# Softmax instructions over two steps, and attention placed behind the QK projection, in a chunked cross-attention kernel

**Profiler page.** The page is one execution under the profiler, slowest core; times in us unless marked ns, Lnnn a source line. Parts: engine busy times, 40 slices in busy tenths (PEclk is TensorE's granted clock), DMA queues, the critical chain, the costliest instruction groups (busy, mean ns, idle before and its releaser), DMA issues.

```text
span 1128.5 us, 67619 instructions
## 1 busy us (share of the span) xinstructions
PE 1088.4 (96%) x29976; PEld 715.3 (63%) x29976; DVE 1034.6 (92%) x1906; ACT 852.1 (76%) x1482; POOL 882.6 (78%) x840
## 2 busy tenths in 40 slices
PE   6999999999999999999999999999999999999982
PEld 4666666666666666666666666666666666666651
DVE  4999999999999999999999999999999999999983
ACT  5777687777878778687787868778687787878764
POOL 2678788778778888788788778888788788778773
PEclk9999999999999999999999999999999999999987
DMA  4222243332423324243332434324243332423224
GB/s 131 69 70 87 81 137 100 118 114 86 151 85 120 115 97 144 80 136 103 117 121 80 143 88 125 115 97 144 79 136 103 114 120 85 152 84 119 87 70 150
DMA packets 66948, 122.86 MB, mean 109 GB/s; under 512 B 8288, under 2 KB 9312, under 8 KB 66656
## 3 DMA queue, kind: packets, MB, share of 16 engines
q1 hardware_dynamic: 66656, 118.52, 33.1%
HBM read 84.94 MB, written 33.55 MB: 105 GB/s over the span
## 4 chain that ended last, share of the span: by engine, by line
PE 93%; DVE 3%; issue 2%; ACT 1%; DMA 1%; POOL 0%; SPq 0%; ACTq 0%; DVEq 0%; POOLq 0%
PE ring_bank L692 42%; PE ring_bank L812 15%; PE t_bank L767 13%; PE o_bank L753 10%; PE s_bank L728 9%; PE s_bank L719 4%; DVE probs L607 1%; DMA w_rows<-in_L_xattn_W_in_dram 1%; ACT w_t L550 0%; DVE pt_lo L619 0%; DVE row_max L594 0%; DVE row_sum L600 0%; POOL z_sb L422 0%; DVE q_sb L587 0%; DVE stats L641 0%
## 5 line engine op out<-in xcount | busy, mean ns | idle before, releaser
L462 POOL TENSOR_TENSOR probs<-probs,row_inv 128x512 f32<-128x512 f32 x256 | 270.7, 1058 | 110.2 <-DVE row_inv L614 110.1
L507 ACT ACTIVATE pt_hi<-t_bank 128x512 f16<-128x512 f32 x256 | 154.6, 604 | 187.6 <-PE t_bank L767 187.6
L594 DVE TENSOR_REDUCE row_max<-s_bank 128x8 f32<-128x512 f32 x256 | 175.3, 685 | 49.4 <-PE s_bank L728 47.0
L428 POOL TENSOR_TENSOR v_sb<-v_whole,v_sb 128x512 f16<-128x512 f32 x128 | 148.4, 1159 | 70.2 <-ACT v_whole L501 68.7
L422 POOL TENSOR_TENSOR z_sb<-y_sb,x_sb 128x512 f32<-128x512 f32 x128 | 163.0, 1273 | 21.1 <-DVE y_sb L631 12.6
L607 DVE TENSOR_TENSOR probs<-s_bank,row_max 128x512 f32<-128x512 f32 x256 | 174.4, 681 | 0.0
L619 DVE TENSOR_TENSOR pt_lo<-t_bank,pt_hi 128x512 f16<-128x512 f32 x256 | 166.6, 651 | 8.1 <-ACT pt_hi L507 5.9
L767 PE MATMUL t_bank<-ident,probs 128*128 128x128 f32 x1024 | 168.9, 287 | 4.7 <-DVE pt_lo L619 3.0
L600 DVE TENSOR_REDUCE row_sum<-probs 128x8 f32<-128x512 f32 x256 | 173.0, 676 | 0.0
L454 POOL TENSOR_TENSOR ctx_lo<-ctx_raw,ctx_hi 128x512 f16<-128x512 f32 x127 | 145.6, 1168 | 30.5 <-ACT ctx_hi L475 30.3
L539 ACT ACTIVATE probs<-probs 128x512 f32<-128x512 f32 x256 | 162.7, 636 | 4.4 <-DVE probs L607 3.7
(11 more groups left out here) (62 smaller groups left out, 2147.8 us busy)
## 6 DMA issues: line engine op xcount, KB each, us to landing
ctx_raw<-in_ctx_dram SPq DMA_DIRECT2D x128, 256.0 KB, 3.1
x_sb<-in_x_dram SPq DMA_DIRECT2D x128, 256.0 KB, 3.1
mask<-in_mask_Bx1x_ff_dram SPq DMA_DIRECT2D x64, 256.0 KB, 3.2
out_dram<-w_rows SPq DMA_DIRECT2D x64, 256.0 KB, 2.4
out_dram<-w_t SPq DMA_DIRECT2D x64, 256.0 KB, 2.3
w_rows<-in_L_xattn_W_in_dram SPq DMA_DIRECT2D x3, 256.0 KB, 5.7
w_rows<-in_L_xattn_W_out_dram SPq DMA_DIRECT2D x1, 256.0 KB, 6.4
b_in_col<-in_L_xattn_b_in_dram SPq DMA_DIRECT2D x1, 3.0 KB, 5.1
```

The costliest lines, as they stand in the source:

```text
L462: pool.tensor_tensor(p3, p3, inv, ALU.mult).then_inc(normed, 1)
L594: dve.tensor_reduce(by_row(row_max[r % 2]), s_rows(r), AX.X, ALU.max).then_inc(max_done, 1)
```

**Timings so far.**

| what | value |
|---|---|
| median of 3 runs | 1131.5 us (1130.06 to 1132.67) |
| the profiled execution | 1130.24 us, its span 1128.5 us |
| TensorE matmul busy | 1088.4 us (96%) |
| VectorE busy | 1034.6 us (92%) |
| GpSimd busy | 882.6 us (78%) |
| ScalarE busy | 852.1 us (76%) |
| mean granted TensorE clock | 0.991 |
| chain that ended last, TensorE's share | 93% |

**Task.**

```python
def _chunk_attn(q, k, v, masks, W_in, b_in, W_out, b_out):   # N, C, T = 16, 256, 2048
    qh, kh, vh = proj(q, Wq, bq), proj(k, Wk, bk), proj(v, Wv, bv)   # (N, T/64, 64, 8, 32)
    scores = jnp.einsum('bnqhd,bnkhd->bnhqk', qh, kh) * scale
    scores = scores + jnp.where(km[:, :, None, None, :] > 0, 0.0, NEG)
    attn = jax.nn.softmax(scores, axis=-1)
    out = jnp.einsum('bnhqk,bnkhd->bnqhd', attn, vh).reshape(N, T, C)
    out = out @ W_out.T + b_out
    return out.transpose(0, 2, 1) * masks
out = _chunk_attn(ctx, ctx, ctx, masks, ...) + x
mu = jnp.mean(out, axis=2, keepdims=True)
var = jnp.mean(jnp.square(out - mu), axis=2, keepdims=True)
return (out - mu) * jax.lax.rsqrt(var + EPS)
```

**Change tried.** Row maximum, subtraction, sum, inverse (VectorE), exponential (ScalarE) and normalization (GpSimd) each become one instruction for two steps, issued once in two steps; `probs` becomes three buffers of two steps in place of four of one. On VectorE the subtraction now stands right behind the maximum (both in the even step), the inverse right behind the sum (both in the odd step). On TensorE, the odd step's attention moves behind the QK projection, and its transposes behind attention, ahead of the V projection; the even step keeps its order. The instructions of TensorE are the same ones.

```diff
+PAIRS = 3
-        row_max = [sb(f"row_max{i}", [P, 8], F32) for i in range(2)]
-        probs = [sb(f"probs{i}", [P, 4 * P], F32) for i in range(4)]
+        row_max = [sb(f"row_max{i}", [P, 16], F32) for i in range(2)]
+        probs = [sb(f"probs{i}", [P, 8 * P], F32) for i in range(PAIRS)]
...
+        def pair_of(at, lag=0):
+
+            r = scores_of(at, lag)
+            return None if r is None or r % 2 else r
...
-                r = scores_of(at, 1)
+                r = pair_of(at, 1)
...
-                    pool.tensor_tensor(p3, p3, inv, ALU.mult).then_inc(normed, 1)
+                    pool.tensor_tensor(by_row(probs_of(r)), by_row(probs_of(r)), inv, ALU.mult).then_inc(normed, 2)
...
-                    nc.scalar.activation(probs[r % 4][:, :], probs[r % 4][:, :], ACT.Exp, scale=1.0 / Q_GAIN).then_inc(exp_done, 1)
+                    nc.scalar.activation(probs_of(r)[:, :], probs_of(r)[:, :], ACT.Exp, scale=1.0 / Q_GAIN) \
+                        .then_inc(exp_done, 2)
...
-                r = scores_of(at)
+                r = pair_of(at)
                 if r is not None:
 
-                    wait(dve, at, scored, SB, r + 1)
-                    dve.tensor_reduce(by_row(row_max[r % 2]), s_rows(r), AX.X, ALU.max).then_inc(max_done, 1)
-                r = scores_of(at, 1)
+                    wait(dve, at, scored, SB, r + 2)
+                    dve.tensor_reduce(row_max[r // 2 % 2][:, :], by_row(s_bank), AX.X, ALU.max).then_inc(max_done, 2)
+
+                    wait(dve, at, max_done, SB, r + 2)
+                    wait(dve, at, turned, SB, r - 2 * PAIRS + 2)
+                    dve.tensor_tensor(by_row(probs_of(r)), by_row(s_bank),
+                                      row_max[r // 2 % 2][:, :].unsqueeze(2).to_broadcast([P, 16, CHUNK]),
+                                      ALU.subtract).then_inc(shifted, 2)
+                r = pair_of(at, 1)
                 if r is not None:
...
+                    wait(dve, at, exp_done, SB, r + 2)
+                    dve.tensor_reduce(row_sum[r // 2 % 2][:, :], by_row(probs_of(r)), AX.X, ALU.add).then_inc(sum_done, 2)
+
+                    wait(dve, at, sum_done, SB, r + 2)
+                    wait(dve, at, normed, SB, r - 2)
+                    dve.reciprocal(row_inv[r // 2 % 2][:, :], row_sum[r // 2 % 2][:, :]).then_inc(inv_done, 2)
...
+            def turn_probs(at):
+                r = scores_of(at, 3)
+                if r is not None:
+
+                    wait(pe, at, normed, SB, r + 1)
+                    wait(pe, at, pt_lo_done, SB, r)
...
+            def attend(at):
                 for r in (scores_of(at, 5), scores_of(at, 4)) if at.i % 2 else ():
...
                     ins.then_inc(scored, 2)
...
+                if at.i % 2 == 0:
+                    turn_probs(at)
...
                     if j in (1, 2):
                         turn_weights(j + 1)
+                attend(at)
+                if at.i % 2:
+                    turn_probs(at)
                 w = v_of(at)
```

More of the change, by code:

```diff
@@ L157, in build @@
         v_whole = sb("v_whole", [P, 2, C], F32)
-        row_max = [sb(f"row_max{i}", [P, 8], F32) for i in range(2)]
-        row_sum = [sb(f"row_sum{i}", [P, 8], F32) for i in range(2)]
-        row_inv = [sb(f"row_inv{i}", [P, 8], F32) for i in range(4)]
-        probs = [sb(f"probs{i}", [P, 4 * P], F32) for i in range(4)]
+        row_max = [sb(f"row_max{i}", [P, 16], F32) for i in range(2)]
+        row_sum = [sb(f"row_sum{i}", [P, 16], F32) for i in range(2)]
+        row_inv = [sb(f"row_inv{i}", [P, 16], F32) for i in range(2)]
+        probs = [sb(f"probs{i}", [P, 8 * P], F32) for i in range(PAIRS)]
         pt_hi = [sb(f"pt_hi{i}", [P, 4 * P], F16) for i in range(2)]
@@ L299, in o_tile, with probs_of, probs_block @@
             return half_of(o_bank, c)[:, (g * 2 + s) * CHUNK:(g * 2 + s + 1) * CHUNK]
[L301 to L305, removed]
         def by_row(tile):
-            return tile[:, :].rearrange("p (b a) -> p b a", b=2)
+            return tile[:, :].rearrange("p (a k) -> p a k", k=CHUNK)
+        def pair_of(at, lag=0):
+            r = scores_of(at, lag)
+            return None if r is None or r % 2 else r
+        def probs_of(r):
+            return probs[r // 2 % PAIRS]
+        def probs_block(r, k):
+            first = k // G * UNIT + r % 2 * (UNIT // 2) + k % G * P
+            return probs_of(r)[:, first:first + P]
         def v_part(w, part):
@@ L455, in step @@
                                            ctx_hi[v % 2][:, ci, :], ALU.subtract).then_inc(ctx_lo_done, 1)
-                r = scores_of(at, 1)
+                r = pair_of(at, 1)
                 if r is not None:
-                    wait(pool, at, inv_done, SB, r + 1)
-                    p3 = probs[r % 4][:, :].rearrange("p (a k) -> p a k", k=CHUNK)
-                    inv = row_inv[r % 4][:, :].unsqueeze(2).to_broadcast([P, 8, CHUNK])
-                    pool.tensor_tensor(p3, p3, inv, ALU.mult).then_inc(normed, 1)
+                    wait(pool, at, inv_done, SB, r + 2)
+                    inv = row_inv[r // 2 % 2][:, :].unsqueeze(2).to_broadcast([P, 16, CHUNK])
+                    pool.tensor_tensor(by_row(probs_of(r)), by_row(probs_of(r)), inv, ALU.mult).then_inc(normed, 2)
             all_steps(pool, step)
@@ L534, in step @@
                                              bias=q_bias[:, g:g + 1]).then_inc(qk_hi_done, 1)
-                r = scores_of(at)
+                r = pair_of(at)
                 if r is not None:
-                    wait(act, at, shifted, SB, r + 1)
-                    nc.scalar.activation(probs[r % 4][:, :], probs[r % 4][:, :], ACT.Exp, scale=1.0 / Q_GAIN).then_inc(exp_done, 1)
+                    wait(act, at, shifted, SB, r + 2)
+                    nc.scalar.activation(probs_of(r)[:, :], probs_of(r)[:, :], ACT.Exp, scale=1.0 / Q_GAIN) \
+                        .then_inc(exp_done, 2)
                 v = ctx_split_of(at)
@@ L589, in step @@
                        .then_inc(done, 1)
-                r = scores_of(at)
+                r = pair_of(at)
                 if r is not None:
-                    wait(dve, at, scored, SB, r + 1)
-                    dve.tensor_reduce(by_row(row_max[r % 2]), s_rows(r), AX.X, ALU.max).then_inc(max_done, 1)
-                r = scores_of(at, 1)
-                if r is not None:
-                    p3 = probs[r % 4][:, :].rearrange("p (a k) -> p a k", k=CHUNK)
-                    wait(dve, at, exp_done, SB, r + 1)
-                    dve.tensor_reduce(row_sum[r % 2][:, :], p3, AX.X, ALU.add).then_inc(sum_done, 1)
@@ L694, in project @@
                 return ins
+            def turn_probs(at):
[3 more added lines that the diff above has]
+                    wait(pe, at, pt_lo_done, SB, r)
+                    if r == 0:
+                        pe.wait_ge(y_bias_ready, 1)
+                    for k in range(4):
+                        ins = nc.tensor.transpose(t_bank[:, k * P:(k + 1) * P],
+                                                  probs_block(r, k), ident[:, :])
+                    ins.then_inc(turned, 1)
+            def attend(at):
+                for r in (scores_of(at, 5), scores_of(at, 4)) if at.i % 2 else ():
+                    if r is None:
+                        continue
+                    q, w = r % SU, r // 2
+                    wait(pe, at, pt_lo_done, SB, r + 1)
+                    if r == 0:
+                        wait(pe, at, q_lo_done, UB * G, 1)
+                    if r % 2 == 0:
+                        wait(pe, at, v_lo_done, SB // 2, w + 1)
+                        wait(pe, at, o_hi_done, SB // 2, w)
+                    for g in range(G):
+                        for turn in range(2):
+                            for k, (part, pt) in enumerate(((HI, pt_hi), (LO, pt_hi), (HI, pt_lo))):
+                                for quarter in range(4):
+                                    c, side, up = (quarter + turn) % 2, quarter // 2, quarter % 2
+                                    rows = slice(64 * c, 64 * c + 64)
+                                    head = slice(QUARTER * quarter, QUARTER * (quarter + 1))
+                                    pcol = (side * G + g) * P + CHUNK * up
+                                    ins = nc.tensor.matmul(
+                                        o_tile(c, g, r % 2)[head, :],
+                                        v_sb[w % VS][rows, r % 2, part, P * g + head.start:P * g + head.stop],
+                                        pt[r % 2][rows, pcol:pcol + CHUNK],
+                                        start=k == 0, stop=k == 2, tile_position=(64 * c, head.start))
+                    ins.then_inc(attended, 1)
             def step(at):
```

**Effect.** Run time went up by 6.9%.

The changed kernel takes 1207.8 us (median of 4 runs, 1206.65 to 1208.62) where the kernel before takes 1130.8 us beside it: the ratio is 1.0686, with a 95% interval from 1.0654 to 1.0718. It is 77 us slower, 0.6 us in each of the 128 pairs of steps.

What follows compares the result with a forecast made beforehand. TensorE was taken to bound the steady part; 1131.5 us less 1 us at the end, where VectorE is busiest, plus about 1 us for late copies gave 1131.5 us, range 1126.5 to 1140.

Steps and rivals of the forecast that it cites:

- The step that failed: On TensorE: no instruction removed, four tile-size changes in two steps as before; savings elsewhere off the path unless a wait forms.
- That TensorE bounds the steady part: From one score block to the next: TensorE busy for all 8.39 us at full clock, VectorE for 7.86 us.
- That attention's move restores its slack over `pt_lo`: Even step: attention, one QK projection (1.3 us) later, again has 0.3 to 0.6 us of slack; no TensorE wait.
- The saving on VectorE: Softmax on VectorE: fewer passes save about 0.4 us in two steps; after result waits some 0.25 us remains.
- The slower side that was named: Late odd transposes: 2.4 us to empty their bank; TensorE waiting 0.1 us in 128 pairs gives 1144 us; slower 0.32.

**Why the prediction was wrong.**

The forecast was no change, 1131.5 us with a range up to 1140; the kernel took 1207.8 us against 1130.8 us.

**The main cause.** TensorE runs out of fetched instructions. Moving attention behind the QK projection left only four transposes and the V projection, 1.9 us, between attention and the scores of the next pair of steps, and these two are the parts with by far the most instructions for their time, some 190 and 200 in about 1 us each. In the kernel before, 256 instructions around either of them mostly lasted 4.1 to 4.4 us; in the changed kernel those from attention to the scores last 3.1 us and the others 5.4 us. Each block of 256 is brought by one packet of about 1 us, TensorE went on some 1.4 us after a late one had landed, and in the traces before and after no packet began less than 3.3 us after the one before it. So the short block is often used up before the next is there: 62 gaps over 0.5 us at steps of exactly 256 instructions, 71.6 us against 4.3 us before. Behind five of them the granted clock stood at its lower level (1.2 GHz); in all it stood there 14.2 us longer than before, which by an estimate loses another 7 us. With the TensorE order changed alone the kernel took 1208.5 us, with the softmax over two steps alone 1153.8 us and hardly any such stall. Four matmuls added between attention and the scores cost the kernel before 101 us and the changed one 62 us, and cut its gaps from 71.6 to 28.3 us: lengthening the stretch, without any change of order, wins back 39 us of what it costs.

**The step that failed: "The change removes no TensorE instruction and leaves the order of tile shapes alike ... what it saves elsewhere is off the path, as long as no new wait forms."** I asked only whether another engine could make TensorE wait. The new wait has no semaphore: the same instructions in another order are used up unevenly, and the unevenness brought most of the 6.9%, with the number of instructions unchanged.

**That TensorE bounds the steady part** was right, and still is: a pair of steps without a stall takes 8.39 us from scores to scores, as before.

**That attention's move restores its slack over `pt_lo`** (the low part of the transposed probabilities, the last that attention waits for) was right. In the whole change TensorE waited 4.2 us for it, 3.3 us before; with the softmax over two steps alone, attention in its old place, it waited 21.9 us. This is most of why the losses don't add: 24.6 us for the softmax alone and 79 us for the order alone, beside 77 us for both.

**The saving on VectorE**, estimated at 0.25 us in two steps, did not come: its busy time fell from 1034.6 to 1031.2 us, 0.03 us in two steps. In the changed kernel the subtraction starts 1.30 us after the maximum begins, and the reciprocal 1.29 us after the sum (medians of 128), where the estimate had 1.1 us for the pass and 0.08 for the wait.

**The slower side that was named**, TensorE waiting 0.1 us in each pair for the transposes' bank, did not come: that wait was 3.8 us in all, 3.0 us before. VectorE did idle, as it said, 72.4 us in front of `pt_lo` in the steady part (1.2 us before), but with 85% busy it had that time.

**What stays open.** The trace tells which of the short blocks stall, but not why. Of the 84 blocks in the changed kernel with under 3.3 us of work, 55 ended in a gap over 0.5 us. In these 55 the packet of the next block (packets and blocks counted in order) began 1.0 to 3.7 us after the block's first instruction, 2.05 us in the median; in the other 29 it began at most 1.3 us after it, and in 18 of them before it. What makes a packet begin late was not settled, nor whether the kernel's data transfers hold it back. The length of a block is not all: with the output projection moved between attention and the scores, on the whole change, every block of the steady part (60 to 1060 us) lasted 4.08 us or more, as in the kernel before, and still 16 gaps (16.1 us; 11 of them in that part) remained where that kernel has 5, and the kernel took 1164.4 us. Nor was the instruction count alone varied: empty instructions were not in the program that ran, and counting ones slowed the matmuls, to 1691 us.

**What to carry to other kernels.**

In a long unrolled TensorE program, count instructions per microsecond as well as the busy time: small-tile stretches (some 200 instructions in 1 us) should lie well apart, with large matmuls between them. An idle that the profile puts down to "issue", in the middle of instructions that wait for nothing and at multiples of one distance in the instruction stream, was instruction fetch here; a reordering that leaves every dependency satisfied can still create it. And test the halves of a change that does two things: here one half repaired a wait that the other half made, and brought a larger cost of its own.

**What was not expected of the hardware.**

The kernel before already ran near the edge: its blocks of 256 instructions mostly lasted 4.1 to 4.4 us, and the median stalled block of the changed kernel took 4.4 us with its stall, 3.1 us of them at work. About 1.4 us pass between the end of an instruction packet and TensorE's next instruction (1.21 to 1.73 us over 62 stalls), more than the packet's own 1 us. Three instructions that only count up a semaphore, behind each projection matmul (one behind each of V's), made the kernel 50% slower, though nothing waited for them.
